# Later waits on VectorE in the feed-forward part, and a last down product in two halves

**Trace summary.** The page is one execution under the profiler, slowest core; times in us unless marked ns, Lnnn a source line. Parts: engine busy times, 40 slices in busy tenths (PEclk is TensorE's granted clock), DMA queues, the critical chain, the costliest instruction groups (busy, mean ns, idle before and its releaser), DMA issues.

```text
span 2038.1 us, 40475 instructions; the slowest of 8 cores (2017.0 to 2038.1 us)
## 1 busy us (share of the span) xinstructions
PE 1896.5 (93%) x14882; PEld 1025.8 (50%) x14882; DVE 1217.5 (60%) x1836; ACT 944.8 (46%) x1261; POOL 367.6 (18%) x444
## 2 busy tenths in 40 slices
PE   3699999899998787999999999999999999999997
PEld 3477777677776433444444444444444444444443
DVE  0265665777876648876556556556556556555553
ACT  1366667576765532335334434434434444344340
POOL 2011111122221127401111102102112112111110
PEclk9899999999998888999999999999999999999999
DMA  9989797577767624263562662652753653644636
GB/s 145 246 220 259 228 263 227 156 207 226 224 204 209 201 77 124 47 155 92 146 145 88 161 141 77 175 124 84 159 137 93 161 125 103 155 115 123 145 81 178
DMA packets 263264, 317.37 MB, mean 156 GB/s; under 512 B 176928, under 2 KB 205728, under 8 KB 258976
## 3 DMA queue, kind: packets, MB, share of 16 engines
q1 hardware_dynamic: 215328, 197.34, 36.9%
q0 software_dynamic: 47744, 117.45, 22.6%
HBM read 251.82 MB, written 37.75 MB: 142 GB/s over the span
## 4 chain that ended last, share of the span: by engine, by line
PE 85%; DMA 6%; DVE 4%; issue 3%; another core or an unknown queue 1%; ACT 1%; POOL 0%; SPq 0%; DVEq 0%; POOLq 0%; ACTq 0%
PE pb L779 24%; PE pb L842 16%; PE pb L600 10%; PE pS L779 7%; PE pb L613 5%; PE pb L714 4%; PE pb L724 3%; PE pD L842 3%; PE pS L842 3%; PE pD L779 2%; DMA wk_sb<-wk 2%; PE pb L647 1%; DMA w_hbm<-p0w 1%; DMA s1x<-s_hbm 1%
## 5 line engine op out<-in xcount | busy, mean ns | idle before, releaser
L842 PE MATMUL pb<-ring,hqT 128*128 128x512 fp8e4 x1536 | 418.6, 379 | 4.1 <-DVE ht L1061 4.1
L842 PEld LDWEIGHTS pb<-ring,hqT 128*128 128x128 f16 x1536 | 149.8, 98 | 189.3 <-issue 10.6
L779 PE MATMUL pb<-wgs,xA 128*128 128x512 fp8e4 x896 | 229.7, 378 | 7.6 <-DVE ht L1061 0.9
L536 POOL TENSOR_TENSOR ht<-ht,hq 128x512 f32<-128x512 f32 x112 | 141.6, 1265 | 499.9 <-ACT hq L1382 499.9
L1403 ACT ACTIVATE ht<-ht,cons,qm 128x1024 f32<-128x1024 f32 x128 | 148.5, 1231 | 96.0 <-DVE qm L1116 89.6
L1061 DVE TENSOR_TENSOR ht<-pb,ht 128x512 f32<-128x512 f32 x128 | 88.5, 692 | 154.9 <-ACT ht L1363 101.0
L779 PE MATMUL pb<-wus,xS 128*128 128x512 fp8e4 x672 | 172.5, 379 | 0.0
L600 PE MATMUL pb<-xTb,wq_sb 128*128 128x128 bf16 x2048 | 131.7, 230 | 43.6 <-DMA wq_sb<-wq 25.7
L1363 ACT ACTIVATE ht<-pb,cons,xsc 128x512 f32<-128x512 f32 x128 | 99.5, 777 | 150.9 <-PE pb L779 102.7
L1124 DVE TENSOR_SCALAR hq<-ht 128x1024 f16<-128x1024 f32 x128 | 95.0, 748 | 107.7 <-DMA hqT<-hq 77.4
L1096 DVE TENSOR_REDUCE amp<-ht 128x1 f32<-128x1024 f32 x128 | 154.9, 1210 | 1.8
(11 more groups left out here) (145 smaller groups left out, 3037.4 us busy)
## 6 DMA issues: line engine op xcount, KB each, us to landing
ring<-w_hbm SPq DMA_DIRECT2D x128, 512.0 KB, 4.7
x_c<-x SPq DMA_DIRECT2D x32, 512.0 KB, 6.9
s_hbm<-x_c SPq DMA_DIRECT2D x32, 512.0 KB, 6.0
p0in<-wg POOLq DMA_DIRECT2D x32, 512.0 KB, 6.9
p0in<-wu POOLq DMA_DIRECT2D x32, 512.0 KB, 6.4
p0in<-wd POOLq DMA_DIRECT2D x32, 512.0 KB, 5.2
s1x<-s_hbm SPq DMA_DIRECT2D x32, 512.0 KB, 3.6
r2t<-s_hbm SPq DMA_DIRECT2D x32, 512.0 KB, 5.1
```

Of the source, the lines that this page charges most:

```text
L536: eng.tensor_tensor(hsl, hsl, gsc[p % 2], ALU.mult).then_inc(p_m1, 1)
L779: mm = eng.matmul(bank[:], xo[:, x0 + ic * 128:x0 + (ic + 1) * 128], wsb[:, w0 + ic * step:w0 + ic * step + 512], start=first and ic == 0, ...
L842: mm = eng.matmul(bk[r][:], hqT[k][:, kt * 128:(kt + 1) * 128], ring[l % 4][:, wo_:wo_ + 512], start=(kt == 0), stop=(kt == 31))
```

**Starting point.**

| what | us |
|---|---|
| median of 3 runs | 2034.79 (2031.06 to 2038.64) |
| profiled execution, its own time | 2039.7 |
| its span on the slowest core | 2038.1 (cores: 2017.0 to 2038.1) |
| PE busy | 1896.5 (93%) |
| DVE busy | 1217.5 (60%) |
| ACT busy | 944.8 (46%) |
| POOL busy | 367.6 (18%) |
| PE busy in 1340 to 1570 us | 227.43 of 230, granted clock 1.00 |

**Task.**

```python
def _weight_quant(w):
    scale = 1.0 / jnp.clip(jnp.mean(jnp.abs(w)), 1e-05)
    wq = jnp.clip(jnp.round(w * scale), -1.0, 1.0) / scale
    return w + jax.lax.stop_gradient(wq - w)
def _act_quant(x):
    scale = 127.0 / jnp.clip(jnp.max(jnp.abs(x), axis=-1, keepdims=True), 1e-05)
    xq = jnp.clip(jnp.round(x * scale), -128.0, 127.0) / scale
    return x + jax.lax.stop_gradient(xq - x)
def _bitlinear(x, w):
    return jnp.einsum('bsi,oi->bso', _act_quant(x), _weight_quant(w))
...
gate = jax.nn.silu(_bitlinear(x, w_gate))
up = _bitlinear(x, w_up)
return _bitlinear(gate * up, w_down)
...
x = _layernorm(x + _L0_attn_ref(x, L0_attn_W_q, L0_attn_W_k, L0_attn_W_v, L0_attn_W_o), axis=-1)
x = _layernorm(x + _L0_ffn_ref(x, L0_ffn_w_gate, L0_ffn_w_up, L0_ffn_w_down), axis=-1)
```

**Change tried.** Four things are changed. `p1` loses its wait for `v_m0`. In `down`, the waits for `v_m0` (and `v_m1` in the early rounds) move from the head of the product to the first matmul of chunk 1. The last down product is a function of its own: for the first 16 of the 32 inner blocks it goes on as before, block by block through the four banks; the other 16 are done bank by bank, so that the four banks are finished one after the other, and each signals `t_dr`. The pieces of the ring are signalled free once each for the first half (four signals), and the ring loads are as before. VectorE treats each half of 512 output columns of each chunk when its bank is done: residual, then the statistics of that half; a chunk's `normalise` follows its second half.

```diff
             def p1(n, p):
                 q = last_user(n, p)
                 e.wait_ge(s_g0, q + 1)
                 e.wait_ge(s_g1, q + 1)
-                e.wait_ge(v_m0, q + 1)
                 if q < 8 * NPL:
                     e.wait_ge(v_m1, q + 1)
...
+            def down_last(m):
+                bk = SETS[(m + 1) % 2]
+                q = 8 * m + 7
+                e.wait_ge(s_g0, q + 1)
+                e.wait_ge(s_g1, q + 1)
+                e.wait_ge(v_m0, q + 1)
+                def part(k, dh, kt):
+                    l = 8 * m + kt // 4
+                    e.wait_ge(d_ring[l % 4], 16 * (l // 4 + 1))
+                    e.wait_ge(d_hT[place(m, k, kt // 8) % 8], 16 * (m + 1))
+                    wo_ = kt % 4 * 1024 + dh * 512
+                    return eng.matmul(bk["abce"[2 * k + dh]][:], hqT[k][:, kt * 128:(kt + 1) * 128],
+                                      ring[l % 4][:, wo_:wo_ + 512],
+                                      start=(kt == 0), stop=(kt == 31))
+                for kt in range(16):
+                    for k in range(2):
+                        for dh in range(2):
+                            mm = part(k, dh, kt)
+                    if kt % 4 == 3:
+                        mm.then_inc(t_dr, 1)
+                for k in range(2):
+                    for dh in range(2):
+                        for kt in range(16, 32):
+                            mm = part(k, dh, kt)
+                        mm.then_inc(t_dr, 1)
...
             def down(m, n):
                 e.wait_ge(s_g0, q + 1)
                 e.wait_ge(s_g1, q + 1)
-                e.wait_ge(v_m0, q + 1)
-                if q < 8 * NPL:
-                    e.wait_ge(v_m1, q + 1)
                 for kt in range(32):
                     l = 8 * m + kt // 4
                     e.wait_ge(d_ring[l % 4], 16 * (l // 4 + 1))
                     for k, r0, r1 in ((0, "a", "b"), (1, "c", "e")):
+                        if k == 1:
+                            e.wait_ge(v_m0, q + 1)
+                            if q < 8 * NPL:
+                                e.wait_ge(v_m1, q + 1)
                         e.wait_ge(d_hT[place(m, k, kt // 8) % 8], 16 * (m + 1))
...
-            down(NP - 1, NP - 1)
+            down_last(NP - 1)
...
+            for k in range(2):
+                c = 2 * NP - 2 + k
+                i = 4 * (NP - 1) + 2 * k
+                e.wait_ge(d_r2[k], 16 * NP)
+                for dh in range(2):
+                    sl = slice(dh * 512, (dh + 1) * 512)
+                    e.wait_ge(t_dr, 8 * (NP - 1) + 5 + 2 * k + dh)
+                    eng.scalar_tensor_tensor(r2t[k][:, sl], SETS[NP % 2]["abce"[2 * k + dh]][:],
+                                             hsc[:, c % 4:c % 4 + 1],
+                                             r2t[k][:, sl], ALU.mult, ALU.add).then_inc(v_dn, 1)
+                    e.wait_ge(v_dn, i + dh + 1)
+                    eng.bn_stats(bn6b[:, 12 * k + 6 * dh:12 * k + 6 * dh + 6], r2t[k][:, sl]
+                                 ).then_inc(v_bn2, 1)
+                e.wait_ge(v_bn2, i + 2)
+                e.wait_ge(v_y, 2 * (NP - 2) + k + 1)
+                eng.bn_aggr(bnmvb[:, 2 * k:2 * k + 2], bn6b[:, 12 * k:12 * k + 12]
+                            ).then_inc(v_ag2, 1)
+                normalise(NP - 1, k)
```

More of the change, by code:

```diff
@@ L1296, in vector @@
                         h_round(n, k, j)
[L1297 to L1303, removed]
+            for k in range(2):
+                residual(NP - 2, k)
+            for k in range(2):
+                stats(NP - 2, k)
+            for k in range(2):
+                normalise(NP - 2, k)
+            for k in range(2):
+                c = 2 * NP - 2 + k
[15 more added lines that the diff above has]
+                normalise(NP - 1, k)
         def scalar(eng):
```

**Forecast.** TensorE was taken as the limit, busy 227 us of every 230 us, so only its bubbles and the tail could give time. Gains of 20.6 + 2.9 + 1.7 = 25.2 us gave about 2010 us, range 2003 to 2018.

**After the run.** The edit saved 1.2% of the run time.

The changed kernel takes 2012.33 us (median of 4 runs) where the kernel before, run beside it, takes 2034.51 us: a ratio of 0.988, 95% interval 0.9863 to 0.9896, or 24 us less (21 to 28 us). One of the four runs took 2116.69 us, with the cores of one die at a lower granted clock; such runs occur with every kernel that was run more than once here (up to 2187.81 us), and they count in the medians but not in the ratios. The other three lie between 2008.71 and 2012.85 us. The profiled execution took 2008.71 us.

A forecast was written before the change was run, and what follows sets the result against it.

The forecast's parts named there:

- The gaps ahead of the blocks: TensorE's wait for VectorE's multiply before a column block's first product: 0.25 us each, 84 times, about 20.6 us gained.
- The start of the down product: Wait before the down product's first matmul, 0.33 us from the multiply's end: 0.2 us gained 14 times, 2.9 us.
- The work behind the last matmul: Tail from the last matmul to the last normalise's end: 8.4 us now, about 4.3 us after the change.
- The stall that the new order of the last down product brings: Last ring load needed 2.6 us after possible issue, landing after 5.4 us: about 2.5 us of new TensorE stall.
- The last product as a whole: Last down product: shorter tail behind the last matmul, less the new stall on the ring, net gain 1.7 us.
- The strongest way to the other side: Denser stream lowers granted clock from 1.00 to 0.97 over 1,100 us: costs 33 us, about 2043 us; chance of slower 0.02.

**Why the prediction was right in its total, and which step missed.**

The main cause of the gain is one wait. Ahead of most column blocks TensorE waited for a multiply on VectorE whose result the block's first product doesn't need, and whose bank it doesn't write. The multiply ended 0.11 us after the point at which that product could have started, and the weight load, which otherwise runs 0.21 us ahead, could begin only then. With this wait alone taken out, the time from the first matmul on the summed weights (`wT`) to the last down matmul fell from 1121.9 to 1101.0 us, within 0.2 us on every core, and the kernel took 2019.02 us against 2039.29 us. That is 20.9 us of the 25.7 us that a core gains. The whole change brings this time to 1100.5 us in the mean, and what lies behind it from 12.9 to 8.6 us. The steps of the prediction, one by one:

- The gaps ahead of the blocks: forecast 84 times 0.25 us and written as 20.6 us (the product is 21.0 us); measured 20.9 us. On core 5 of the kernel before, 84 first products start late, 82 of them by 0.25 us and two by 0.60 us. A wait kept in the same place, but for a multiply that had ended long before, gave the same 1100.9 us and a time of 2017.87 us, so it is the unmet wait and not the instruction that cost the time. The Trainium skill, "TensorE: Matmul & The Clock Gate", section "Step-by-step: what each phase is for", says that the queue pulls weight loads ahead of matmuls in flight, so that the next weights load under the running matmul. The traces agree: the load begins 0.21 us ahead of its matmul where the wait is met and 0.03 us ahead of it where it isn't.
- The start of the down product, in each of 14 rounds: forecast 0.2 us each, 2.9 us. With only its wait for the multiply moved behind its first two matmuls, the time between the same two marks fell by 3.0 us. The first matmul starts 0.46 us earlier, and 0.25 us is lost again before the product behind the first four, whose operand VectorE finishes only then.
- The work behind the last matmul: forecast to shrink from 8.4 to 4.3 us up to the end of the last normalise; measured 4.1 us, and 12.9 to 8.6 us up to the end of the span.
- The stall that the new order of the last down product brings: here one step missed. The prediction let only the last load of down weights come too late, by about 2.5 us (its own figures, 5.4 us to land and 2.6 us until it is needed, make 2.8 us). In the changed kernel the load before it is late too, on all eight cores. On core 3 that load was issued at 1979.41 us, TensorE needed it at 1984.34 us (72 matmuls after 1968.81), and it landed at 1985.47 us, after 6.1 us where 5.4 us was assumed. This second lateness adds nothing to the sum, as TensorE can't finish before the last load is there: on every core the two delays together are what the last load alone makes, 1.5 to 3.8 us and 2.4 us in the mean. That this is so near the forecast is in part luck. The last load landed after 3.75 to 6.00 us, 4.6 us in the mean, and not after 5.4; but it was issued 0.25 us after the point from which the 2.6 us count, and the first matmul starts 0.12 us after the landing, so 4.6 - 2.6 + 0.25 + 0.12 makes the 2.4 us. With 20 instead of 16 inner blocks done ahead of the bank by bank part, these loads had 2.6 us more, and of the six cores that kept their clock five lost at most 0.3 us.
- The last product as a whole: forecast 1.7 us less. Put alone into the kernel before, it lengthened the time up to the last matmul by 2.8 us and shortened what lies behind it by 4.3 us, 1.5 us less. The three parts measured alone add up to 20.9 + 3.0 + 1.5 = 25.4 us, the whole change to 25.7 us.
- The total: 2010 us forecast, 2012.33 us measured. The forecast gain was 25.2 us. The two medians are 22 us apart, the ratio of 0.988 is 24 us (21 to 28), and by core the traces show 25.7 us. The time is that of the slowest core, and cores leave the attention part up to 21 us apart (first matmul on the summed weights at 882.2 to 903.3 us in the kernel before), so the time of single runs can't resolve the last 3 us; the traces by core do.
- The strongest way to the other side, a lower clock by the denser stream, didn't come in the profiled execution: there the granted clock was 1.00 from 890 us to the last matmul on seven cores, and on core 6 all but 3.4 us of it.

**What to carry to other kernels.**

On an engine that is busy for 99% of a stage, look at what lies between one product and the next: a gap of 0.25 us that recurs 84 times is worth more than all the work at the end, and it shows as a weight load that begins 0.03 us ahead of its matmul instead of 0.21 us. Put each wait at the first instruction that touches what it protects, and ask at once which wait comes next behind it, as that one bounds the gain. When a last product is reordered so that its results come out one after the other, count when each operand buffer is freed and needed again, and compare this time with how long such a load takes to land (3.75 to 6.00 us for the last one here, with 2.6 us at hand): here 2.5 us of the 4.3 us gained behind the last matmul were paid ahead of it.

**What the runs showed of the hardware.**

The wait instructions that stand between the event that came last and the weight load add up, about 0.11 us for each. With one of them it took 0.11 to 0.12 us from the end of the multiply to the weight load (the first product of a block, all 84 times in the kernel before), 0.12 us from the end of the addition (1940.17 to 1940.29 us in the changed kernel) and 0.10 us from the landing of the last ring load (1987.36 to 1987.46 us). With two it took 0.22 us (from the multiply to the first down matmul of chunk 1 in the changed kernel, 1939.31 to 1939.53 us) and 0.21 us (the load before the last, 1985.47 to 1985.68 us), with three 0.33 us (the start of the down product in the kernel before, 1968.12 to 1968.45 us). No run was made for this purpose, so it is a reading of six places and not a proof. A wait that had been met long before cost nothing visible: 1100.9 us with it, 1101.0 us without.

The clock after a short wait wasn't the same on all cores. On core 6 of the changed kernel TensorE, dense before, sat idle for 2.29 us up to 1984.65 us, waiting for the ring. The granted clock (the column after POOL) was still 1.00 in the wait. From 1984.7 to 1988.1 us, when TensorE had gone on, it was at its lower level of 1.2 GHz, 0.50, and then back at 1.00. The windows across the change show it:

```profile
1982.40:1984.70 2.30, 0.05 (x1) 0.08 (x2) 0.00 (x0) 0.00 (x0) 0.00 (x0) 1.00 0.87 255
...
1984.60:1986.00 1.40, 1.35 (x4) 0.43 (x4) 0.00 (x0) 0.00 (x0) 0.00 (x0) 0.54 0.91 348
1986.00:1988.00 2.00, 1.64 (x5) 0.44 (x4) 0.00 (x0) 0.00 (x0) 0.00 (x0) 0.50 0.73 299
...
1988.20:1990.00 1.80, 1.80 (x10) 0.80 (x9) 1.29 (x2) 0.00 (x0) 0.00 (x0) 1.00 0.04 16
```

With the last product alone changed, core 5 waited 3.00 us and went on at 1.00:

```profile
2011.90:2014.00 2.10, 1.90 (x9) 0.75 (x10) 0.00 (x0) 0.00 (x0) 0.00 (x0) 1.00 0.84 283
```

And on cores 2 and 3 of the kernel with 20 inner blocks ahead in its last product, the clock fell from 1.00 to 0.81 at about 1946.6 us and stayed there up to the last matmul, while TensorE was busy for 79.92 of the 80 us from 1900 us on; cores 0 and 1 of the same die kept 1.00. In that window these two kernels run the same code, so the 20 blocks didn't cause it. Why the clock fell in some of these places and not in others stays open.
